# Centred rows of the first expert layer by products, epsilon as a third triple of the variance aggregate, and residual weights moved between queues

## The chip, the cores and the metric

The kernel runs on all 8 cores of one Trainium2 chip. Each core does an eighth of the rows on its own: core pairs share a batch entry, and no core waits for another. The time is that of the slowest core, in microseconds (us) on the device.

## What is computed

`x` is (4, 512, 128), `ctx` is (4, 32, 128). Four sublayers follow each other, each behind a layernorm without gain and offset, each with its residual:

```python
x = x + xattn0(_layernorm(x), ctx, ctx, Wq, bq, Wk, bk, Wv, bv, Wo, bo)   # 16 heads of 8, 32 keys
x = x + moe0(_layernorm(x), We, be, Wg, bg)       # 8 experts 128x128, softmax gate, top 2, renormalised
x = x + memory(ctx, _layernorm(x), conv_w, conv_b)  # a strided convolution and a shift of rows
x = x + moe1(_layernorm(x), w_router, w1, w2, w3)   # 8 experts, silu(x w1) * (x w3), then w2, top 2
```

with `_layernorm(x) = (x - mean) / sqrt(var + 1e-5)` over the 128 features. The gates pick the two largest logits, so products that lead to logits are made in two parts, high and low (a float32 rounded to the fast float32r format, and its remainder).

## The kernel before

Each core holds 256 rows as two tiles of 128, TAIL and HEAD, always in the order TAIL, HEAD (`ORDER`). There is no scheduler: each engine has a hand-written list of instructions, which it works through in order, and semaphores join the lists. So the order of the text within an engine's block is the order in time.

- **SyncE** issues the loads at the start in this order: x, keys, the attention pack (Wv, Wo), the pack of the first FFN, w1, w3, convolution weights, w2.
- **TensorE** (`pe`): a row of filler products (`keep_clock`) at the start, then keys, q, the row maxima, the scores by key chunk c (`scores`, `less_maxima`), the values (`values`, line 772), the output product into `ps_o` (`start_output` puts bias and residual there, line 789 adds attention times Wo), the transposes of the centred rows (line 799, in `transposed`), logits (lines 808 and 812), experts (three passes of 512 columns a half: high by high, high by low, low by high), the mix, the shift and convolution (`ps_moved`), and then the last FFN: 11 chunks of up-projection w1 and w3 (`first`), and behind them the down-projection (`second`). `first(0)` waits for the residual weights `w1_lo`, and ahead of its w3 half for `w3_lo`.
- **VectorE** (`dve`): `moments` (line 447) and `variance` (line 451) give mean and variance of a tile, `offset` (line 459) adds epsilon, `centre` (line 455) subtracts the mean, `x_low` (line 473) makes the low part of the transposed rows, `route` (lines 479 to 529) the gates, `mix` (line 629) sums half of the experts. `after(n)` makes VectorE wait for its own earlier result.
- **ScalarE** (`act`): `x_high` (line 341) makes high parts, `negate` (line 336) writes minus the high-rounded weight into the `lo` tiles of w1, w3 and w2, `exponentials`, half of the experts' weighting (line 394), the high parts of the weights, silu.
- **GpSimd** (`pool`): `deviation` (line 293) raises the variance to the power −0.5 (`rstd`), it makes low parts of the first FFN's weights (line 314) and of the hidden units (line 327), and issues three adding DMAs (lines 318 to 322) which read w1, w3 and w2 from memory once more and add them onto the negated values, so that `lo` becomes the remainder.

The four layernorms are numbered k = 0 to 3; `NORM = (1, 3)` are the two ahead of the expert layers. Only for those the centred rows, without the factor rstd, go through the logits; rstd is applied to the logits and to the gates. For k = 1 both tiles are scaled at once (`BY_TILE` holds the others). Two lines of the output stage, before:

```python
                pe.matmul(ps_o[t][:, 0:D], ones[:, :], bo, start=True, stop=False)
                pe.matmul(ps_o[t][:, 0:D], ident, x[:, t, :], start=False, stop=False)
```

Of the kernel before, what the change touches and what calls it, by code (L numbers as in the profile page):

```python
# [14 lines left out]
def block_program(nc, x_rows, key_pack, bias_rows, attn_pack, ffn0_pack, be, conv_pack, ctx_rows, w13_pack, w2_pack, out):  # L15
    f32 = mybir.dt.float32
    f32r = mybir.dt.float32r
    ALU = mybir.AluOpType
# [46 lines left out]
    SPLIT = 8  # L65
    ROUND_LAG = 2
# [4 lines left out]
    with es:  # L71
# [6 lines left out]
        def flat(v):  # L78
# [28 lines left out]
        bv, bo, conv_b = [rows[:, D * i:D * i + D] for i in range(3)]  # L107
        bg = rows[:, 3 * D:3 * D + E]
        attn_in = sb("attn_in", [P, 2 * D])
        Wv, Wo = [attn_in[:, D * i:D * i + D] for i in range(2)]  # L110
# [28 lines left out]
        bn = sb("bn", [P, LNS, TILES, 6])  # L139
        mean_var = sb("mean_var", [P, LNS, TILES, 2])  # L140
        var_eps = sb("var_eps", [P, LNS, TILES])
# [4 lines left out]
        xc = [sb(f"xc{k}", [P, TILES, D]) for k in range(2)]  # L146
# [18 lines left out]
        scaled, weight = sb("scaled", [P, TILES, E]), sb("weight", [P, TILES, E])  # L165
# [19 lines left out]
        ps_pv, ps_aT, ps_o = {HEAD: bank[2], TAIL: bank[3]}, {HEAD: bank[6], TAIL: bank[7]}, {HEAD: bank[4], TAIL: bank[5]}  # L185
        ps_xT = {HEAD: bank[0], TAIL: bank[1]}
        ps_bg = bank[3]
        ps_logits = [bank[2], bank[4]]
        ps_experts = {HEAD: [bank[4], bank[5]], TAIL: [bank[6], bank[7]]}
        ps_gate0T, ps_mix = bank[3], {HEAD: bank[0], TAIL: bank[1]}  # L190
        ps_convZ, ps_moved = bank[6], {HEAD: bank[3], TAIL: bank[2]}
# [15 lines left out]
        w1_negated, w3_negated, w2_negated = sem("w1_negated"), sem("w3_negated"), sem("w2_negated")  # L207
# [14 lines left out]
        centred = [sem(f"centred{k}") for k in range(2)]  # L222

        ffn0_hi_late, ffn0_lo, w1_hi, w1_lo, w3_hi, w3_lo = (sem(s) for s in (
            "ffn0_hi_late_s", "ffn0_lo_s", "w1_hi_s", "w1_lo_s", "w3_hi_s", "w3_lo_s"))
# [54 lines left out]
        def _(pool):  # L280
# [8 lines left out]
            def deviation(k):  # L289

                for n, at in enumerate([slice(t, t + 1) for t in ORDER] if k in BY_TILE else [slice(0, TILES)]):
                    pool.wait_ge(var_ready[k], n + 1)
                    pool.tensor_tensor(rstd[:, k, at], var_eps[:, k, at], minus_half[:, at], ALU.pow).then_inc(rstd_ready[k], 1)  # L293
# [18 lines left out]
                               ).then_inc(K_all_lo_ready, 1)  # L312
            pool.wait_ge(ffn0_hi_late, 1)
# [7 lines left out]
            pool.wait_ge(w2_negated, 2)  # L321
            pool.dma_start(w2_p[lo][:, :], w2_pack[:, 0:P * SPLIT], accum_op=ALU.add).then_inc(w2_lo, 16)
            deviation(2)
            deviation(3)
            for c in range(SPLIT):
                pool.wait_ge(hidden_hi, c + 1)
                pool.tensor_tensor(hidden_p[lo][:, c, :], hidden[:, c, :], hidden_p[hi][:, c, :].bitcast(f32), ALU.subtract  # L327
                                   ).then_inc(hidden_lo, 1)

        @block.scalar  # L330
        def _(act):
# [6 lines left out]
            def x_high(k):  # L338
                for t in ORDER:
                    act.wait_ge(xT_psum[k], turn(t))  # L340
                    act.activation(xT_p[k][hi][:, cols(t)], ps_xT[t][:, 0:P], ACT.Copy).then_inc(xT_hi[k], 1)
# [35 lines left out]
            for t in ORDER:  # L377
                act.wait_ge(aT_psum, turn(t))
                act.activation(aT[:, t, :], ps_aT[t][:, 0:P], ACT.Copy).then_inc(aT_ready, 1)
            negate(w1_p[lo], w13_in[:, 0, :], PIECES[1], w1_negated)  # L380
            act.wait_ge(ld_w3, 16)
            negate(w3_p[lo], w13_in[:, 1, :], PIECES[1], w3_negated)
            x_high(0)
            negate(w3_p[lo], w13_in[:, 1, :], PIECES[0], w3_negated)
            act.wait_ge(ld_w2, 16)
            negate(w2_p[lo], w2_in, slice(P * SPLIT // 2, P * SPLIT), w2_negated)
            exponentials(0)
            negate(w2_p[lo], w2_in, slice(0, P * SPLIT // 2), w2_negated)

            act.wait_ge(weight_ready, 1)  # L390
            for t in ORDER:
                act.wait_ge(expert_psum, 2 * turn(t))
# [16 lines left out]
            high_part(w2_p, w2_in, slice(0, P * SPLIT), w2_hi)  # L409
# [22 lines left out]
        def _(dve):  # L432
# [13 lines left out]
            def moments(k, v, t):  # L446
                return step(dve.bn_stats(bn[:, k, t, :], v))  # L447

            def variance(k, t, made):
                after(made)  # L450
                return step(dve.bn_aggr(mean_var[:, k, t, :], bn[:, k, t, :]))

            def centre(layer, v, t):

                dve.tensor_scalar(xc[layer][:, t, :], v, mean_var[:, NORM[layer], t, 0:1], None, ALU.subtract  # L455
                                  ).then_inc(centred[layer], 1)

            def offset(k, tiles):
                dve.tensor_scalar(var_eps[:, k, tiles], mean_var[:, k, tiles, 1], EPS, None, ALU.add).then_inc(var_ready[k], 1)  # L459

            def deviation(k, v, t):
                after(variance(k, t, moments(k, v, t)))
                offset(k, slice(t, t + 1))
# [6 lines left out]
            def x_low(k):  # L470
                for t in ORDER:
                    dve.wait_ge(xT_hi[k], turn(t))
                    dve.tensor_tensor(xT_p[k][lo][:, cols(t)], ps_xT[t][:, 0:P], xT_p[k][hi][:, cols(t)].bitcast(f32),
# [5 lines left out]
            def route(k):  # L479
# [33 lines left out]
                n = step(dve.reciprocal(inv[k][:, :], total[k][:, :]))  # L513
                if k == 0:

                    after(chosen)
                    m = step(dve.tensor_tensor(scaled[:, :, :], picked[k][:, :, :], bc(rstd[:, NORM[k], :]), ALU.mult))
                    after(n)
                    dve.tensor_tensor(gate[k][:, :, :], picked[k][:, :, :], bc(inv[k][:, :]), ALU.mult).then_inc(gate_ready[k], 1)
                    after(m)  # L520
# [488 lines left out]
```

## Time and profile before

| | us |
|---|---|
| median of 3 runs | 45.57 |
| lowest, highest | 45.45, 46.97 |
| the profiled execution | 45.52 |
| its span on the slowest core (core 5) | 43.7 |
| its spans on the eight cores | 43.0 to 43.7 |
| busy on that core: TensorE | 39.3 |
| VectorE | 30.8 |
| ScalarE | 26.8 |
| GpSimd | 17.1 |

The span runs from the first to the last instruction of a core; what lies between it and the run's time is start and end. Busy times say how full an engine is, not what bounds the kernel: fillers count as busy too. What bounds it is read from the chain of waits that ended last, stretch by stretch.

### The profile page before, as it was taken

The page shows a single profiled execution, that of the slowest core. Times are in us where ns is not written, and L with a number is a line of the kernel's source. Part 1 is how long each engine was busy: PE and PEld are TensorE (multiplying, and loading weights), DVE is VectorE, ACT ScalarE, POOL GpSimd, SP SyncE. Part 2 cuts the span into 40 slices and gives each one's busy share as a digit, 9 for nine tenths or more (in the row PEclk, how much of TensorE's full clock was granted, in tenths as well). Part 3 has the DMA queues.
Part 4 walks back from the last instruction along what each step waited for, and adds up shares of the span by engine and source line. Part 5 has one row for each costly group of instructions (what it writes and reads, how often), then busy time and mean ns, then how long its engine had stood idle before and what let it go on. Part 6 is the DMA issues. An engine that isn't in the chain of part 4 may idle for free.

```text
span 43.7 us, 850 instructions; the slowest of 8 cores (43.0 to 43.7 us)
## 1 busy us (share of the span) xinstructions
PE 39.3 (90%) x268; PEld 35.7 (82%) x268; DVE 30.8 (71%) x133; ACT 26.8 (61%) x68; POOL 17.1 (39%) x33
## 2 busy tenths in 40 slices
PE   0999998999999999999999998999999999999600
PEld 0999895979998879878997984999999999989200
DVE  2878584999053778999987698795379999983000
ACT  3950556045963959659992994459757898830300
POOL 4772609000092029944023455000006999970000
PEclk9999999999999999999999999999999999999999
DMA  0296879999998510009899999990000000000011
GB/s 0 68 206 139 113 263 240 290 299 314 300 316 300 229 38 0 0 5 144 178 211 211 216 196 214 217 202 11 0 7 0 15 0 0 0 0 0 0 54 66
DMA packets 1798, 5.53 MB, mean 127 GB/s; under 512 B 225, under 2 KB 770, under 8 KB 1794
## 3 DMA queue, kind: packets, MB, share of 16 engines
q1 hardware_dynamic: 1360, 3.52, 29.5%
q0 software_dynamic: 432, 1.97, 23.4%
q8 instruction: 2, 0.03, 0.3%
q14 instruction: 2, 0.02, 0.1%
q10 hardware_dynamic: 2, 0.00, 0.0%
HBM read 5.35 MB, written 0.13 MB: 125 GB/s over the span
## 4 chain that ended last, share of the span: by engine, by line
PE 65%; DVE 22%; issue 3%; ACT 2%; POOL 1%; DVEq 0%
PE bank L697 10%; PE bank L707 10%; PE bank L701 9%; PE bank L698 9%; DVE mixed L629 5%; PE bank L772 4%; DVE bn L447 3%; PE bank L919 3%; DVE xc L455 2%; PE bank L727 2%; PE bank L745 2%; PE bank L718 2%; PE bank L799 1%; DVE x L635 1%; DVE xn L467 1%
## 5 line engine op out<-in xcount | busy, mean ns | idle before, releaser
L327 POOL TENSOR_TENSOR hidden_lo<-hidden,hidden_hi 128x256 fp32r<-128x256 f32 x8 | 5.8, 740 | 6.4 <-ACT hidden_hi L427 6.2
L707 PE MATMUL bank<-idle_operand 128*128 128x256 f32 x31 | 7.2, 380 | 1.2 <-DVE idle_operand L532 1.2
L293 POOL TENSOR_TENSOR rstd<-var_eps,minus_half 128x1 f32<-128x1 f32 (+1 forms) x7 | 4.0, 572 | 8.3 <-DVE var_eps L459 8.3
L707 PEld LDWEIGHTS bank<-idle_operand 128*128 128x128 f32 x31 | 6.0, 270 | 1.2 <-DVE idle_operand L532 1.2
L697 PE MATMUL bank<-x1T_hi,w_hi 128*128 128x256 f32 x22 | 6.5, 294 | 0.0
L701 PE MATMUL bank<-x1T_lo,w_hi 128*128 128x256 f32 x22 | 6.3, 285 | 0.0
L698 PE MATMUL bank<-x1T_hi,w_lo 128*128 128x256 f32 x22 | 6.2, 281 | 0.0
L676 DVE TENSOR_TENSOR gated<-bank,silu_h 128x256 f32<-128x256 f32 x11 | 4.5, 420 | 1.0 <-ACT silu_h L417 0.6
L682 DVE TENSOR_TENSOR hidden<-bank,gated 128x256 f32<-128x256 f32 x11 | 4.5, 416 | 0.7 <-PE bank L935 0.7
L697 PEld LDWEIGHTS bank<-x1T_hi,w_hi 128*128 128x128 f32 x22 | 4.1, 188 | 0.1
L336 ACT ACTIVATE w_lo<-w_in 128x768 fp32r<-128x768 f32 (+2 forms) x6 | 4.2, 732 | 0.0
L701 PEld LDWEIGHTS bank<-x1T_lo,w_hi 128*128 128x128 f32 x22 | 4.1, 188 | 0.0
L698 PEld LDWEIGHTS bank<-x1T_hi,w_lo 128*128 128x128 f32 x22 | 4.1, 188 | 0.0
L427 ACT ACTIVATE hidden_hi<-hidden 128x256 fp32r<-128x256 f32 x8 | 3.4, 419 | 1.3 <-DVE hidden L682 1.3
L417 ACT ACTIVATE silu_h<-bank 128x256 f32<-128x256 f32 x11 | 4.0, 368 | 0.0
L333 ACT ACTIVATE w_hi<-w_in 128x768 fp32r<-128x768 f32 (+2 forms) x5 | 3.9, 830 | 0.0
L314 POOL TENSOR_TENSOR ffn_lo<-ffn_in,ffn_hi 128x528 fp32r<-128x528 f32 x1 | 1.3, 1314 | 4.4 <-ACT ffn_hi L333 4.4
L394 ACT ACTIVATE weighted<-bank,weight 128x128 f32<-128x128 f32 x8 | 2.2, 356 | 0.5 <-DVE weight L521 0.5
L697 PE MATMUL bank<-hidden_hi,w_hi 128*128 128x256 f32 x8 | 2.3, 293 | 0.0
L701 PE MATMUL bank<-hidden_lo,w_hi 128*128 128x256 f32 x8 | 2.2, 281 | 0.0
L698 PE MATMUL bank<-hidden_hi,w_lo 128*128 128x256 f32 x8 | 2.2, 280 | 0.0
L835 PE MATMUL bank<-weighted,diagonals 128*128 128x128 f32 x16 | 2.1, 275 | 0.0
(175 smaller groups left out, 102.1 us busy)
## 6 DMA issues: line engine op xcount, KB each, us to landing
w_in<-w_pack SPq DMA_DIRECT2D x3, 704.0 KB, 10.5
w_lo<-w_pack POOLq DMA_DIRECT2D x2, 704.0 KB, 9.0
ffn_in<-ffn_pack SPq DMA_DIRECT2D x1, 520.0 KB, 6.6
w_lo<-w_pack POOLq DMA_DIRECT2D x1, 512.0 KB, 11.1
conv_w<-conv_pack SPq DMA_DIRECT2D x1, 256.0 KB, 11.0
keys_in<-key_pack SPq DMA_DIRECT2D x1, 145.0 KB, 3.3
x<-x_rows SPq DMA_DIRECT2D x1, 128.0 KB, 2.5
attn_in<-attn_pack SPq DMA_DIRECT2D x1, 128.0 KB, 3.1
```

Source lines behind the costliest of these rows:

```text
L293: pool.tensor_tensor(rstd[:, k, at], var_eps[:, k, at], minus_half[:, at], ALU.pow).then_inc(rstd_ready[k], 1)
L327: pool.tensor_tensor(hidden_p[lo][:, c, :], hidden[:, c, :], hidden_p[hi][:, c, :].bitcast(f32), ALU.subtract).then_inc(hidden_lo, 1)
L333: act.activation(part[hi][:, at], whole[:, at], ACT.Copy).then_inc(ready, 1)
L336: act.activation(low[:, at], whole[:, at], ACT.Copy, scale=-1.0).then_inc(ready, 1)
L417: act.activation(silu_h[:, c, :], h_bank(c, 0), ACT.Silu).then_inc(silu_ready, 1)
L427: act.activation(hidden_p[hi][:, c - ROUND_LAG, :], hidden[:, c - ROUND_LAG, :], ACT.Copy).then_inc(hidden_hi, 1)
L676: dve.tensor_tensor(gated[:, c, :], h_bank(c, 1), silu_h[:, c, :], ALU.mult).then_inc(gated_ready, 1)
L682: dve.tensor_tensor(hidden[:, c, :], ps_gate, gated[:, c, :], ALU.mult).then_inc(hidden_ready, 1)
L697: pe.matmul(o, lhs[hi], rhs[hi], start=start, stop=False)
L698: pe.matmul(o, lhs[lo], rhs[hi], start=False, stop=False)
L701: return pe.matmul(o, lhs[hi], rhs[lo], start=False, stop=stop)
L707: pe.matmul(free_bank[:, 0:S], idle_operand[:, 0:P], idle_operand[:, :], start=True, stop=True)
```

## The change

- Centred rows of norm 1: instead of subtracting the mean on VectorE from the finished output and transposing that, TensorE builds the transposed centred rows at once, in its own bank, from inputs centred beforehand: x + bo less its mean (`xc_bo`) times the identity, plus `Wo_centred` times the attention. `Wo_centred`, `bo_centred` and `xc_bo` are new VectorE steps.
- The bias bo comes as 128 equal rows with the attention pack (64 KB more), GpSimd adds it to x (`x_bo`), and `start_output` is one product a tile, placed ahead of `less_maxima`. `values` does all chunks of TAIL, then all of HEAD.
- Epsilon: `bn` has nine elements instead of six. The last three are written once, (0, 0, 128·eps), and the aggregate reads them as a third triple (count, mean, sum of squares). `offset` and `var_eps` are gone; rstd is made from the aggregate's own output.
- The copies of x1 move from VectorE to ScalarE. The early low part of the first FFN's weights moves from VectorE to GpSimd. The low part of w2 is made by two GpSimd subtractions behind `deviation(3)`; its two negations on ScalarE and its adding DMA go, and w2's high part is made in two pieces.
- On ScalarE `x_high(0)` moves ahead of w1's second negation; w3's two negations change places, with `exponentials(0)` between them.
- Of the fillers around the centred transposes (6 and 3) one stays. The first pass of TAIL's first half of the experts moves between the logit products. `route(0)` makes its weights in two steps, one a tile, with one step less in all. Banks are dealt out anew.

```diff
-        bn = sb("bn", [P, LNS, TILES, 6])
+        bn = sb("bn", [P, LNS, TILES, 9])
@@ gpsimd
-                    pool.tensor_tensor(rstd[:, k, at], var_eps[:, k, at], minus_half[:, at], ALU.pow).then_inc(rstd_ready[k], 1)
+                    pool.wait_ge(var_ready[k], n + 1 if k in BY_TILE else TILES)
+                    pool.tensor_tensor(rstd[:, k, at], mean_var[:, k, at, 1], minus_half[:, at], ALU.pow).then_inc(rstd_ready[k], 1)
...
+            pool.tensor_tensor(x_bo[:, :, :], x[:, :, :], bo_all[:, :].unsqueeze(1).broadcast_to([P, TILES, D]), ALU.add
+                               ).then_inc(x_bo_ready, 1)
+            pool.wait_ge(ffn0_hi_early, 1)
+            pool.tensor_tensor(ffn0_p[lo][:, PIECES0[0]], ffn0_in[:, PIECES0[0]], ffn0_p[hi][:, PIECES0[0]].bitcast(f32),
+                               ALU.subtract).then_inc(ffn0_lo, 1)
...
-            pool.wait_ge(w2_negated, 2)
-            pool.dma_start(w2_p[lo][:, :], w2_pack[:, 0:P * SPLIT], accum_op=ALU.add).then_inc(w2_lo, 16)
             deviation(2)
             deviation(3)
+            for n, at in enumerate(PIECES2):
+                pool.wait_ge(w2_hi, n + 1)
+                pool.tensor_tensor(w2_p[lo][:, at], w2_in[:, at], w2_p[hi][:, at].bitcast(f32), ALU.subtract).then_inc(w2_lo, 1)
@@ scalar
+            x_high(0)
             negate(w1_p[lo], w13_in[:, 0, :], PIECES[1], w1_negated)
+            act.wait_ge(var_ready[1], TILES)
+            for t in ORDER:
+                act.activation(x1[:, t, :], ps_o[t][:, 0:D], ACT.Copy).then_inc(x1_ready, 1)
             act.wait_ge(ld_w3, 16)
+            negate(w3_p[lo], w13_in[:, 1, :], PIECES[0], w3_negated)
+            exponentials(0)
             negate(w3_p[lo], w13_in[:, 1, :], PIECES[1], w3_negated)
-            x_high(0)
-            negate(w3_p[lo], w13_in[:, 1, :], PIECES[0], w3_negated)
-            act.wait_ge(ld_w2, 16)
-            negate(w2_p[lo], w2_in, slice(P * SPLIT // 2, P * SPLIT), w2_negated)
-            exponentials(0)
-            negate(w2_p[lo], w2_in, slice(0, P * SPLIT // 2), w2_negated)
@@ vector
-                return step(dve.bn_aggr(mean_var[:, k, t, :], bn[:, k, t, :]))
+                dve.bn_aggr(mean_var[:, k, t, :], bn[:, k, t, :]).then_inc(var_ready[k], 1)
-                dve.tensor_scalar(var_eps[:, k, tiles], mean_var[:, k, tiles, 1], EPS, None, ALU.add).then_inc(var_ready[k], 1)
...
+                    for t in ORDER:
+                        dve.scalar_tensor_tensor(weight[:, t, :], picked[k][:, t, :], inv[k][:, t:t + 1],
+                                                 rstd[:, NORM[k], t:t + 1].broadcast_to([P, E]), ALU.mult, ALU.mult
+                                                 ).then_inc(weight_ready, 1)
...
+            dve.memset(bn[:, :, :, 6:8], 0.0)
+            dve.memset(bn[:, :, :, 8:9], D * EPS)
...
+            dve.tensor_reduce(sums[:, 0:1], bo_all[:, :], AX.X, ALU.add)
+            n = step(dve.tensor_reduce(sums[:, 1:2], Wo, AX.X, ALU.add))
+            after(n)
+            without_mean(bo_centred[:, :], bo_all[:, :], 0)
+            without_mean(Wo_centred[:, :], Wo, 1)
+            dve.wait_ge(centred_inputs, 1)
+            for t in ORDER:
+                dve.scalar_tensor_tensor(xc_bo[:, t, :], x[:, t, :], mean_var[:, 0, t, 0:1], bo_centred[:, :],
+                                         ALU.subtract, ALU.add).then_inc(centred_inputs, 1)
...
-                centre(0, ps_o[t][:, 0:D], t)
-            offset(1, slice(0, TILES))
+                deviation(1, ps_o[t][:, 0:D], t)
+            x_low(0)
             dve.wait_ge(bg_psum, 1)
-            bias_copied = step(dve.tensor_copy(bg_all[:, :], ps_bg[:, 0:E]))
-            x_low(0)
-            for t in ORDER:
-                dve.tensor_copy(x1[:, t, :], ps_o[t][:, 0:D]).then_inc(x1_ready, 1)
@@ tensor
+            def start_output(t):
+                pe.matmul(ps_o[t][:, 0:D], ident, x_bo[:, t, :], start=True, stop=False)
+            def start_centred(t):
+                pe.wait_ge(centred_inputs, 2 + turn(t))
+                pe.matmul(ps_xT[0][t][:, 0:P], xc_bo[:, t, :], ident, start=True, stop=False)
...
+            attention_transposed(TAIL)
+            start_centred(TAIL)
+            start_centred(HEAD)
+            attention_transposed(HEAD)
+            end_output(TAIL)
+            end_centred(TAIL)
+            end_output(HEAD)
+            end_centred(HEAD)
...
-            keep_clock(bank[7], 6)
-            transposed(0, xc[0], centred[0])
-            keep_clock(bank[7], 3)
+            keep_clock(bank[2], 1)
```

`end_output` is line 789 as before; `end_centred` adds `Wo_centred` times the transposed attention into `ps_xT[0]`. `deviation` on VectorE is now moments and aggregate only.

## Rows read from the trace of the kernel before

**Rows 1.** The page's first line: span of the slowest core
```profile
span 43.7 us, 850 instructions; the slowest of 8 cores (43.0 to 43.7 us)
```

**Rows 2.** Chain that ended last, in time order: start us, us, what
```profile
9.79 0.09 issue
...
10.94 1.74 PE bank L772 x16
...
12.99 0.22 PE bank L768 x2
...
14.06 0.29 ACT aT L379
...
14.39 0.50 PE bank L789 x2
...
16.32 0.36 PE bank L707 x3
16.68 0.39 PE bank L808 x4
...
17.39 0.37 DVE logits L488 x2
...
19.48 2.00 DVE mixed L629 x8
...
28.00 0.36 PE bank L697
```

**Rows 3.** Timeline of VectorE, 12 to 17 us: start, us, what [idle before]
```profile
12.50 0.26 DVE L596 RECIPROCAL rden<-bank 128x16 f32<-128x16 f32 x1 [1.65 <-PE bank L772]
12.79 0.29 DVE L598 TENSOR_TENSOR attn<-bank,rden 128x128 f32<-128x128 f32 x1
...
16.27 0.69 DVE L473 TENSOR_TENSOR x0T_lo<-bank,x0T_hi 128x128 fp32r<-128x128 f32 x2 [0.19 <-ACT x0T_hi L341]
```

**Rows 4.** Timeline of VectorE, the aggregate and epsilon step of norm 2
```profile
22.20 0.18 DVE L451 BATCH_NORM_AGGREGATE mean_var<-bn 128x2 f32<-128x6 f32 x1
22.42 0.15 DVE L459 TENSOR_SCALAR var_eps<-mean_var 128x1 f32<-128x1 f32 x1
```

**Rows 5.** Timeline of TensorE, 28 to 29 us: the first product with w3
```profile
28.52 0.28 PE L697 MATMUL bank<-x1T_hi,w_hi 128*128 128x256 f32 x1
```

**Rows 6.** Timeline of GpSimd, whole span
```profile
12.09 1.31 POOL L314 TENSOR_TENSOR ffn_lo<-ffn_in,ffn_hi 128x528 fp32r<-128x528 f32 x1 [4.38 <-ACT ffn_hi L333]
16.09 0.70 POOL L293 TENSOR_TENSOR rstd<-var_eps,minus_half 128x2 f32<-128x2 f32 x1 [2.69 <-DVE var_eps L459]
16.74 1.04 POOL L318 DMA_DIRECT2D w_lo<-w_pack  x1
17.68 1.01 POOL L320 DMA_DIRECT2D w_lo<-w_pack  x1
...
32.87 0.74 POOL L327 TENSOR_TENSOR hidden_lo<-hidden,hidden_hi 128x256 fp32r<-128x256 f32 x1 [5.96 <-ACT hidden_hi L427]
```

**Rows 7.** Tile w_lo: issue to landing of its three DMAs, core 5, core 0
```profile
DMA to landing us min/median/max: 7.8/10.3/11.1
...
DMA to landing us min/median/max: 6.7/9.1/10.0
```

**Rows 8.** Windows: stretch, us, busy by engine, granted clock, DMA share, GB/s
```profile
26.00:28.00 2.00, 1.83 (x14) 1.36 (x12) 1.52 (x8) 1.23 (x4) 0.55 (x1) 1.00 1.01 203
```

**Rows 9.** Timelines of VectorE and GpSimd where both are active, and one not
```profile
2.50 0.41 DVE L548 COPY V_aug<-key_head_mask 128x16 f32<-128x16 f32 x1
2.68 0.20 POOL L303 MEMSET place_conv<- 128x128 f32 x1
...
10.69 0.16 DVE L590 CAST expert_rows<-expert_mask 128x128 fp32r<-128x128 f32 x1
...
26.45 0.28 DVE L668 TENSOR_SCALAR xn<-xc,rstd 128x128 f32<-128x128 f32 x1
```

**Rows 10.** Timeline of TensorE, 1 to 5 us: the fillers at the start
```profile
1.19 3.57 PE L707 MATMUL bank<-idle_operand 128*128 128x256 f32 x15 [1.19 <-DVE idle_operand L532]
```

## Prediction: what bounds the kernel, what each part costs, and the sum

> **What bounds the kernel now.** I read the spans of the cores first: the slowest is core 5, 43.7 us, and all eight lie within 0.7 us [rows 1]; its granted clock is 1.00 throughout, in the stretch shown too [rows 8]. Everything below is on core 5. The profiled execution took 45.52 us, so 1.8 us lie around the span; it stands 0.05 us under the median of the three runs (45.57), and the sum is made against 45.52. Next came the chain of work that ended last. It falls in three stretches. Up to 14.9 us it runs mostly through TensorE [rows 2]. From the end of the attention's output product at 14.89 to the first product of the last FFN at 28.00 it is a relay: VectorE, TensorE and ScalarE hand one tile to each other, with 2.00 us of mixing by VectorE in the middle (line 629) [rows 2]. From 28.00 on TensorE has its queue full to the last product. So a step that disappears before 28 us brings the last FFN forward by its own length, if everything that FFN needs is there. That last condition made me look at the DMA landings: the timeline of GpSimd, which issues the residual weights w1_lo and w3_lo, and then when they land [rows 7, 8].
>
> **Change, up to attention's output.** The three-fold aggregate drops the epsilon step before each rstd. In norm 0 that brings nothing: TensorE goes from the key product straight into the transposes, and xn of the first tile is there before it.
> start_output moves in front of less_maxima with one product a tile instead of two. A product of this kind is two instructions, 0.22 us (line 768) [rows 2], two tiles 0.44; the 0.09 of waiting at 9.79 absorbs part, so less_maxima and values come 0.35 us later (values at 11.29). GpSimd's x_bo starts behind K_all_lo and, at the 0.74 of a 128x256 step [rows 6], is there a full microsecond before TensorE asks: hidden.
> values, 16 instructions in 1.74 us, end at 13.04. TAIL's half now goes first and ends near 12.2. HEAD's attention follows the last value product by 0.58 (12.50 to 13.08 for a tile [rows 3]), so 13.66. TensorE meanwhile does TAIL's transpose and the two start_centred products (0.12 + 0.44) by 13.60. Before, HEAD's transpose was kept back by start_output and reached ScalarE at 14.06; now it is 13.66 + 0.04 + 0.31 = 14.01. From there to the end of HEAD's output product was 14.89 − 14.06 = 0.83 [rows 2], so 14.84 now: the two edits cancel, −0.05.
> The new VectorE steps (two sums, four three-operand steps, 0.2 to 0.3 us each) follow line 590. The subtraction of line 586 has left to GpSimd, and with it these steps run from about 10.2 (expert_rows at 10.69 [rows 9], less the subtraction's 0.7, plus its own length) to 11.8, inside what was 1.65 us of idleness before 12.50 [rows 3]. Without that cover they would cost up to their length, 1.6 us.
>
> **Centred rows by products.** This is the largest term. Before, 14.89 was followed by moments, aggregate, centre, transpose, high part, low part; HEAD's low part ended at 16.96 (16.27 + 0.69) [rows 3]. Now end_centred follows end_output by 0.22: 15.06. ScalarE's high part of HEAD takes 15.10 to 15.43; VectorE does HEAD's moments and aggregate to 15.38, then TAIL's and HEAD's low part, to 15.87: 1.09 earlier. x1 went to ScalarE, so VectorE is free at once. TensorE has the bias product and one filler (0.12 each, the filler's length), four logit products (0.39), first_pass (0.24, two fillers' width) and by 15.95 the last two logit products, 16.2 with their latency. route starts at 16.3 instead of 17.39 [rows 2]: −1.1. Its rstd comes at about 15.42 + 0.70 = 16.12 and is just in time [rows 6]. ScalarE has x_high, w1's second negation (0.7), two copies (0.5), w3's first negation (0.7) by 17.2, when the exponential is due.
> Behind inv, route had three steps with a wait between the first and the last; now all three start as soon as inv is there: −0.08 (an estimate, one wait's length). mix starts at 18.3. TensorE ends HEAD's first half at 18.1, so mix does not wait.
>
> **The other normalisations.** An epsilon step costs 0.22 us from aggregate to the next start: 22.20 to 22.42 [rows 4]. In norm 2 the next step, x2 of HEAD, also needs TensorE's mix product, which was done about 0.1 us before it was used, so I take −0.13 there; in norm 3, where HEAD's step stands between aggregate and rstd, the whole 0.22. Together 1.1 + 0.08 + 0.13 + 0.22 = 1.53 us by the first product of the last FFN: 28.00 becomes 26.5.
>
> **What is late next: w3_lo.** TensorE first needs it at 28.52 [rows 5]. w1_lo is issued at 16.74 and lands after 7.8 us, w3_lo at 17.68 and lands after 10.3, at 27.98; w2_lo after 11.1 [rows 6, 7]. The slack is 0.54. The three share a queue and its rate is flat, 203 GB/s from 26 to 28 us with the DMA engines fully busy [rows 8]; w3_lo is 704 KB behind 704 KB, so it lands at a fixed time after w1_lo's issue, 27.98 − 16.74 = 11.24, and w2_lo, behind it, does not slow it. Removing w2_lo (512 KB) therefore gives it nothing. w1_lo's issue waits for rstd (16.12) and for w1's second negation, now behind x_high(0), 15.35 + 0.7 = 16.05. So issue 16.12, landing 27.36. w3_lo's own issue moves to 18.0, since its second negation now stands behind exponentials(0); that is before w1_lo's data is through (23.9 at the old 7.8), so the queue has no gap. TensorE would ask for it at 28.52 − 1.53 = 27.0 and gets it at about 27.4: of 1.53 us, 0.4 stay in a new wait. Net −1.13, 45.52 − 1.13 = 44.4 us. The bounds are no wait (44.0) and the second rival below (45.3); I take the flat rate, since the queue was never empty in the rows.
> w2_lo is now two GpSimd subtractions of 128x512. The nearest row is 128x528 in 1.31 [rows 6]: 2.6 us behind the last rstd, 25.4 to 28.0. Its first use is beyond 33 us: hidden, and so is it from GpSimd's next work, which began at 32.87 [rows 6]. ScalarE loses two negations there and gains only the extra piece of w2_hi. The attention pack grows by 64 KB, about 0.2 us of the load queue; the tightest load behind it is the first FFN's, which VectorE took up without waiting; 0.2 more there lies inside the idleness before 12.50.
>
> **Rivals.**
> *Uncapped.* On other cores w3_lo took less: on core 0 the landings are 6.7, 9.1 and 10.0 after issue [rows 7], w3_lo at 26.7. If the core that ends last lands like that one, all 1.53 are kept: 44.0. For it: a spread of over 1 us between two cores with nearly the same issue. Against it: the slowest of eight cores counts, so one late landing is enough.
> *w3_lo is late by its own issue.* If its 10.3 us run from its own issue and not from w1_lo's, it lands at 18.0 + 10.3 = 28.3: TensorE resumes at 28.3 instead of 28.52, gain 0.2, 45.3 us. Against it: w1_lo alone needs 7.8; the lower bound is 18.0 + 7.8 = 25.8. I take 27.4, from the flat rate.
> *GpSimd and VectorE hold each other up.* A VectorE copy of 16 elements took 0.41 us and ended at 2.91, when GpSimd's memset had ended at 2.88; one of 128 elements took 0.16 at 10.69 with GpSimd idle [rows 9]. The change puts 1.3 us subtractions beside VectorE's expert_rows copy (slack 0.45) and beside route(1). If route(1) waits for the second one (until 28.0), its gates come at about 29.6 and TensorE asks for them at 29.4: 0.2 more, up to 1.3 if two waits fall in it: 44.6 to 45.5. Against it: a VectorE scaling at 26.45 ran in 0.28 beside GpSimd's power and 0.29 without it [rows 9], though that power is one element a row.
> The Trainium skill, SBUF — State Buffer, "Who interferes with whom", says that a VectorE instruction with two SBUF inputs and a GpSimd one that reads SBUF wait for each other whole; the copy of 16 elements agrees with an exclusive hold, and no row shows the two-input case. By that rule alone the sum would be about 44.6.
> *Slower: the clock falls.* Eight of nine fillers around the centred transposes go; the granted clock has been 1.00, but the products show two speeds. Filler products took 3.57/15 = 0.238 us at the start [rows 10] and 0.36/3 = 0.12 at 16.32 [rows 2], so a slow TensorE doubles. It decides if TensorE is slow for the twelve 512-column passes (two fillers each, 0.23): +2.8 less 0.6 of slack, and 45.52 − 1.1 + 2.2 = 46.6. Against it: the new products fill the gap the fillers stood in; TensorE's longest idle stretch from 13 to 16.2 is about 0.3.
> *No change.* The relay may gain only the epsilon steps, if the low parts wait for something I missed: 45.52 − 0.4 = 45.1.
>
> **How the numbers follow.** Capped at w3_lo, 44.15 to 44.75: 0.42. Uncapped, 43.8 to 44.15: 0.20. w3_lo by its own issue, or GpSimd and VectorE holding each other up, 44.75 to 45.4: 0.22. No change, 44.9 to 45.4: 0.09. Slower: 0.07. About 2% is what a measurement of this kernel can tell from no change; that bound below is 44.66. Of the capped case about nine tenths lie under it (0.38), with the uncapped 0.20 and a little of the third: faster 0.60, same 0.33, slower 0.07. The range 43.9 to 45.2 leaves out a part of the uncapped, the top of the third and fourth, and the slower case, some 0.2 together.
>
> **What would show it.** On the slowest core: less_maxima about 0.35 later; HEAD's output product ending at 14.8 to 14.9; route at 16.3; mix at 18.3; w1_lo issued at 16.1 and w3_lo at 18.0; w3_lo landing near 27.4 and TensorE waiting for it, some 0.4, before the second group of products of the last FFN; then 15.2 us to the end as before. Wrong if route starts after 16.8, if w3_lo lands after 27.8, or if filler or expert products take twice their time.

## The result, and the profile after

The changed kernel took 46.38 us in its profiled execution and 47.29 in the median of six runs (46.38 to 49.92); the kernel before, on the same chip, 45.60. The ratio of the comparable runs is 1.023, 95% interval 1.017 to 1.029: the change is slower, by about 1 us. Forecast were 44.4 us, with a range of 43.9 to 45.2, and a gain of 2.6%. In nearly every kernel of this study, the one before too, single cores are now and then 1 to 3 us late from the start, so the ratios compare each kernel's fastest executions, those within about 1.5% of its best. Where a span is called a median, it is that over all cores of all recorded executions of a kernel.

The spans of the changed kernel's profiled execution, core by core:

```profile
core 0: 44.6 us, clock 0.962
core 3: 43.0 us, clock 1.000
core 4: 43.0 us, clock 1.000
core 5: 43.5 us, clock 1.000
core 7: 42.8 us, clock 1.000
```

Two groups stand out: cores at a granted clock of 1.000 with 42.8 to 43.5 us, under the 43.0 to 43.7 of before [rows 1], and cores at 0.96 with 44.2 to 44.6. One core of the second kind in an execution is enough to lose. The page of core 0 shows where its clock falls:

```profile
PE 39.5 (89%) x262; PEld 36.3 (81%) x262; DVE 31.3 (70%) x129; ACT 26.3 (59%) x69; POOL 20.9 (47%) x36
...
PE   0999998999999999999999909999999999999600
...
PEclk9999999999999999999999999555999999999999
```

Over seven recorded executions of the changed kernel, 20 of 56 cores had a mean clock under 0.98; of the kernel before it was 2 of 256. A slice is 1.1 us, and the three at 5 begin at 27.9: the start of the last FFN runs at half of the full clock, 1.2 instead of 2.4 GHz. Its products show it. Core 0's timeline of VectorE, GpSimd and TensorE around the last normalisation and the start of the last FFN:

```profile
14.97 0.20 DVE L465 BATCH_NORM_AGGREGATE mean_var<-bn 128x2 f32<-128x9 f32 x1
16.12 0.36 DVE L498 SCALAR_TENSOR_TENSOR logits<-bank,rstd,bg_all 128x8 f32<-128x8 f32 x2 [0.52 <-PE bank L834]
18.23 0.60 DVE L635 SCALAR_TENSOR_TENSOR mixed<-bank,weight,x 128x128 f32<-128x128 f32 x2
...
24.98 1.64 DVE L672 TENSOR_SCALAR xn<-xc,rstd 128x128 f32<-128x128 f32 x2
25.27 2.48 POOL L336 TENSOR_TENSOR w_lo<-w_in,w_hi 128x512 fp32r<-128x512 f32 x2
26.53 0.28 DVE L674 COPY x<-bank 128x128 f32<-128x128 f32 x1
26.67 0.33 PE L913 MATMUL bank<-diagonals,xn 128*128 128x128 f32 x1 [1.03 <-DVE xn L672]
27.34 0.29 DVE L483 TENSOR_TENSOR x1T_lo<-bank,x1T_hi 128x128 fp32r<-128x128 f32 x1 [0.33 <-ACT x1T_hi L353]
...
28.28 0.41 PE L702 MATMUL bank<-x1T_hi,w_lo 128*128 128x256 f32 x1
28.50 0.41 PE L705 MATMUL bank<-x1T_lo,w_hi 128*128 128x256 f32 x1
```

The last two products start 0.22 us apart; at full clock (core 4) it is 0.12. The two scalings took 0.28 and 0.29 before (the first is in [rows 9]). Now the second, HEAD's, starts at 25.33 and takes 1.29 in the chain of waits: it ends when the first of GpSimd's two subtractions (2.48/2 = 1.24, from 25.27) ends. TensorE, which had its fillers behind it, idles until 26.67, 1.03 us. All eight cores show this hold and this idle time; on four of them the clock falls, on core 0 at about 27.7, 1 us after TensorE has resumed. Not every VectorE step is held: beside GpSimd's second subtraction, from 26.51 to 27.75, the steps that read a bank of TensorE's results ran at their usual 0.28 and 0.29. The windows of core 0 and, below, of core 4 (columns as in [rows 8]) are alike up to 28 us but for the clock:

```profile
26.00:28.00 2.00, 1.31 (x8) 1.20 (x9) 1.62 (x7) 0.31 (x2) 1.75 (x2) 0.92 0.00 0
28.00:30.00 2.00, 2.00 (x11) 2.00 (x11) 1.45 (x12) 1.74 (x3) 0.00 (x0) 0.50 0.00 0
```

```profile
26.00:28.00 2.00, 1.34 (x10) 1.23 (x10) 1.59 (x8) 0.28 (x2) 1.73 (x2) 1.00 0.01 0
28.00:30.00 2.00, 2.00 (x21) 1.98 (x19) 1.44 (x12) 1.76 (x3) 0.00 (x0) 1.00 0.00 0
```

From 28 to 30 us core 0 has 11 products, core 4 has 21. The cost is the 1.6 us between their spans.

The landings of the two residual weights are the third reading. Core 5, tile w_lo, and its TensorE timeline:

```profile
L329 POOL DMA_DIRECT2D w_lo<-w_pack x1: 1057/1057/1057, 15.8 to 15.8; - x1
L331 POOL DMA_DIRECT2D w_lo<-w_pack x1: 879/879/879, 17.9 to 17.9; - x1
...
DMA to landing us min/median/max: 6.6/8.4/10.3
```

```profile
27.12 0.39 PE L701 MATMUL bank<-x1T_hi,w_hi 128*128 128x256 f32 x1
...
28.23 0.39 PE L701 MATMUL bank<-x1T_hi,w_hi 128*128 128x256 f32 x1 [0.40 <-DMA w_lo<-w_pack]
```

With two transfers the three numbers are w1_lo's landing, the mean, and w3_lo's. On core 5 w3_lo lands 10.3 after 17.9, at 28.2, which is where TensorE's wait of 0.40 ends; it waits even behind the hold. On core 0, issued at 18.16, it took 8.6:

```profile
DMA to landing us min/median/max: 6.8/7.7/8.6
```

### The profile page after: what moved, and what is told of

It reads as the page before. It is cut to its first block, busy times and chain, and to the rows that moved or that the text cites. A ratio compares the mean times of both kernels' runs of the same rounds, so it can differ in the third digit from the quotient of the medians.

```text
span 44.6 us, 843 instructions; the slowest of 8 cores (42.8 to 44.6 us)
## 1 busy us (share of the span) xinstructions
PE 39.5 (89%) x262; PEld 36.3 (81%) x262; DVE 31.3 (70%) x129; ACT 26.3 (59%) x69; POOL 20.9 (47%) x36
## 4 chain that ended last, share of the span: by engine, by line
PE 81%; DVE 9%; issue 2%; POOL 1%; ACT 1%
PE bank L701 11%; PE bank L705 10%; PE bank L702 10%; PE bank L711 10%; PE bank L783 4%; PE bank L863 4%; PE bank L949 3%; DVE xn L672 3%; PE bank L841 2%; PE bank L822 2%; PE bank L726 2%; PE bank L842 2%; PE bank L731 2%; PE bank L801 1%; DVE bn L461 1%
## 5 line engine op out<-in xcount | busy, mean ns | idle before, releaser
L297 POOL TENSOR_TENSOR rstd<-mean_var,minus_half 128x1 f32<-128x1 f32 (+1 forms) x7 | 4.0, 570 | 6.6 <-DVE mean_var L465 6.6
L711 PE MATMUL bank<-idle_operand 128*128 128x256 f32 x23 | 6.0, 410 | 1.2 <-DVE idle_operand L541 1.2
L701 PE MATMUL bank<-x1T_hi,w_hi 128*128 128x256 f32 x22 | 7.0, 319 | 0.0
L705 PE MATMUL bank<-x1T_lo,w_hi 128*128 128x256 f32 x22 | 6.9, 314 | 0.0
L711 PEld LDWEIGHTS bank<-idle_operand 128*128 128x128 f32 x23 | 4.9, 294 | 1.2 <-DVE idle_operand L541 1.2
L701 PEld LDWEIGHTS bank<-x1T_hi,w_hi 128*128 128x128 f32 x22 | 4.8, 220 | 0.1
L705 PEld LDWEIGHTS bank<-x1T_lo,w_hi 128*128 128x128 f32 x22 | 4.8, 218 | 0.0
L702 PEld LDWEIGHTS bank<-x1T_hi,w_lo 128*128 128x128 f32 x22 | 4.7, 215 | 0.0
L348 ACT ACTIVATE w_lo<-w_in 128x768 fp32r<-128x768 f32 (+1 forms) x4 | 3.2, 792 | 0.0
L336 POOL TENSOR_TENSOR w_lo<-w_in,w_hi 128x512 fp32r<-128x512 f32 x2 | 2.5, 1258 | 0.0
```

The source lines that it names most:

```text
L297: pool.tensor_tensor(rstd[:, k, at], mean_var[:, k, at, 1], minus_half[:, at], ALU.pow).then_inc(rstd_ready[k], 1)
L701: pe.matmul(o, lhs[hi], rhs[hi], start=start, stop=False)
L702: pe.matmul(o, lhs[lo], rhs[hi], start=False, stop=False)
L705: return pe.matmul(o, lhs[hi], rhs[lo], start=False, stop=stop)
L711: pe.matmul(free_bank[:, 0:S], idle_operand[:, 0:P], idle_operand[:, :], start=True, stop=True)
```

## The experiments

The theories to be told apart. **H**: a GpSimd subtraction holds VectorE's step until it ends, TensorE idles, and that idleness brings the clock down. **C**: the clock falls because eight fillers are gone. **L** or **W**: w3_lo is late. Numbers of lines below are those of each kernel.

**e1_w2_after_xn.** The changed kernel with one wait:

```diff
+            pool.wait_ge(xn_ready[NORM[1]], TILES)
             for n, at in enumerate(PIECES2):
```

> The changed kernel with one wait more: GpSimd starts its two subtractions for w2_lo only when both tiles of xn of norm 3 are done. Theory H (GpSimd's subtraction, which starts as rstd of HEAD is done, holds VectorE's scaling of HEAD until it ends, TensorE then idles for 1.03 us, and this idleness is what lets the granted clock fall on some cores): the scaling of HEAD takes 0.3 instead of 1.3, the idleness of 1.03 us goes, no core shows a granted clock under 1.00 behind 26 us, spans of 42.0 to 42.8 us, the time 44.0 to 44.6. Rival C (the clock falls because eight fillers are gone, or for a reason of its own): the scaling is short, but cores at 0.96 stay, and the time stays above 45.4. Rival L (the late w3_lo sets the end anyway): clean clocks, but the time only falls to 44.7 to 45.3, with TensorE waiting for w3_lo on most cores.

44.86 us, ratio 0.984 (0.981 to 0.988); no core of 32 under 0.98, median span 42.8. One wait took the kernel from 2.3% slower to 1.6% faster. The hold at the scaling is gone, but the timeline of core 0 shows where it went:

```profile
24.65 0.64 DVE L673 TENSOR_SCALAR xn<-xc,rstd 128x128 f32<-128x128 f32 x2
25.37 2.52 POOL L337 TENSOR_TENSOR w_lo<-w_in,w_hi 128x512 fp32r<-128x512 f32 x2 [0.40 <-DVE xn L673]
26.45 0.24 DVE L505 MAX8 logits<-logits 128x8 f32<-128x8 f32 x2
26.72 1.20 DVE L508 TENSOR_TENSOR below<-logits 128x20 f32<-128x20 f32 x1
...
29.54 0.38 PE L962 MATMUL bank<-diagonals,gate_hilo 128*16 128x128 f32 x2 [0.83 <-DVE gate_hilo L538]
```

A step over 20 elements took 1.20 us: until 27.92, where GpSimd's second subtraction ends at 27.89. So the gates are late, and TensorE waits 0.83 for them, on four other cores 0.33 to 0.63. The step just before it, L505, ran beside the same subtractions and was not held. The time is 0.3 above what H expected and inside rival L's range, and L has its part: on three cores TensorE waits 0.22 to 0.47 us for w3_lo. C falls as the main cause: the fillers are missing here too, and the clock stays.

**e2_fillers_in_gap.** The changed kernel, TensorE kept busy through the hold:

```diff
                 pe.transpose(ps_xT[1][t][:, 0:P], xn[NORM[1]][:, t, :], ident).then_inc(xT_psum[1], 1)
+                if t == TAIL:
+                    keep_clock(bank[7], 9)
```

> The changed kernel with nine fillers of 128x256 between the two transposes of xn of norm 3, where TensorE idled for 1.03 us; the hold itself is left. Theory H with idleness as the cause of the clock's fall: the scaling of HEAD still takes 1.3 us, all cores at 1.00, spans of 42.8 to 43.5, the time 44.6 to 45.3, about 1.3 to 1.8 us less than the changed kernel's. Rival C (the clock falls whatever TensorE does there): cores at 0.96 stay, the time stays at 46.4 or more.

One run of the four can be compared, 45.34, a little above the expected range, so there is no interval; median span 43.1. The two scalings still take 1.66 together, and no core of 32 shows the 0.96 of the fall behind them. So, with the hold left as it was, it is TensorE's idleness that brings the clock down. With the clock kept, the hold's 1 us takes most of what the rest of the change gains: 43.1 against 43.4 of before. Two cores of 32 showed 0.927 all the same, from another place. Core 2: chain, GpSimd, TensorE, windows:

```profile
11.42 1.57 DVE xc_bo L606 x2
```

```profile
11.52 1.33 POOL L325 TENSOR_TENSOR ffn_lo<-ffn_in,ffn_hi 128x528 fp32r<-128x528 f32 x1 [0.44 <-ACT ffn_hi L345]
```

```profile
13.55 0.33 PE L797 MATMUL bank<-diagonals,attn 128*128 128x128 f32 x1 [1.27 <-DVE attn L614]
```

```profile
14.00:15.00 1.00, 1.00 (x9) 0.95 (x9) 0.21 (x1) 0.47 (x2) 0.00 (x0) 0.79 0.61 244
15.00:16.00 1.00, 1.00 (x7) 1.00 (x6) 0.60 (x4) 0.28 (x1) 0.00 (x0) 0.50 0.14 48
```

The same pattern a second time: the new centred inputs (two steps, 0.53 elsewhere) meet GpSimd's second subtraction for the first FFN's weights, TensorE idles 1.27, and half the clock holds up to about 21 us. In the changed kernel two of 56 cores stood at 0.894 with a span of 48.1 us, about the loss of both falls together (0.07 and 0.04; no trace of them was kept). The first of these subtractions holds bo_centred every time, on all eight cores of the changed kernel, but there VectorE has slack. Core 0 of the changed kernel:

```profile
9.49 1.55 POOL L322 TENSOR_TENSOR ffn_lo<-ffn_in,ffn_hi 128x512 fp32r<-128x512 f32 x1 [1.25 <-DVE ffn_hi L588]
9.82 0.28 DVE L599 TENSOR_REDUCE sums<-attn_in 128x1 f32<-128x128 f32 x1
10.32 0.87 DVE L595 SCALAR_TENSOR_TENSOR bo_centred<-sums,attn_in 128x128 f32<-128x128 f32 x1
```

The sum at 9.82 ran beside it at its usual length; bo_centred takes 0.28 when it runs alone.

**e3_w2_after_gates.** The subtractions behind the last gates:

```diff
+            pool.wait_ge(gate_ready[1], 1)
             for n, at in enumerate(PIECES2):
```

> The changed kernel with the two subtractions for w2_lo put behind the last gates of route(1), so that no GpSimd work at all stands beside route(1). Against e1 it shows whether the subtractions hold up route's small two-input steps. If they do (the rule on two-input steps): the last gate step ends 0.3 to 1.3 us earlier than in e1, and TensorE may wait less for the gates, the time up to 0.5 under e1. If they do not: the gates come at the same time as in e1 within 0.1 us, and the time is that of e1, 44.0 to 44.6. The subtractions would then run at about 28.5 to 31, still ahead of the first use of w2_lo near 31.5; if they are too late, TensorE waits there and the time is 0.2 to 0.5 above e1.

Ratio 0.980 (0.967 to 0.993), best run 44.43, median span 42.4 against e1's 42.8; one core of 32 stood at 0.962. `below` is back to 0.18:

```profile
27.04 0.18 DVE L508 TENSOR_TENSOR below<-logits 128x20 f32<-128x20 f32 x1
...
28.52 0.18 DVE L538 TENSOR_TENSOR gate_hilo<-gate,gate_hilo 128x16 fp32r<-128x16 f32 x1
```

The hold of `below` cost 0.4 of median span; the two ratios' intervals overlap. What remains is w3_lo: 0.94 us on core 2, as TensorE's timeline there says:

```profile
27.86 0.39 PE L702 MATMUL bank<-x1T_hi,w_hi 128*128 128x256 f32 x1 [0.94 <-DMA w_lo<-w_pack]
```

**e4_before_w2_subtract.** The converse: the kernel before with the w2 part alone.

```diff
-            pool.dma_start(w2_p[lo][:, :], w2_pack[:, 0:P * SPLIT], accum_op=ALU.add).then_inc(w2_lo, 16)
...
+            for n, at in enumerate(PIECES2):
+                pool.wait_ge(w2_hi, n + 1)
+                pool.tensor_tensor(w2_p[lo][:, at], w2_in[:, at], w2_p[hi][:, at].bitcast(f32), ALU.subtract).then_inc(w2_lo, 1)
```

> The kernel before with the w2 part of the change alone: its adding DMA and its two negations go, w2's high part comes in two pieces, and two GpSimd subtractions stand behind the last rstd. Theory H: the same hold appears without any of the other parts: the scaling of HEAD (line 668 before) takes 1.3 instead of 0.29, TensorE idles about 1 us ahead of its last transpose, some cores fall under 1.00, and the time is 1.0 us over before where the clock holds (46.6) and up to 48.5 where it falls. Rival (the hold needs the other parts' timing): the scaling stays at 0.3 and the time is that of before, 45.5 within 0.3.

48.09 us in the median of five, 47.48 at best. 26 of 40 cores under 0.98, at 0.96; the others at 44.3 to 44.8, 1 us over before. Core 0:

```profile
26.52 1.28 DVE L669 TENSOR_SCALAR xn<-xc,rstd 128x128 f32<-128x128 f32 x1 [0.21 <-POOL rstd L294]
...
27.85 0.33 PE L800 MATMUL bank<-diagonals,xn 128*128 128x128 f32 x1 [1.16 <-DVE xn L669]
```

The w2 part alone brings a loss larger than that of the whole change: all nine fillers stand in this kernel, and the clock falls more often than in the changed one.

**e7_w2_quarter_pieces.** How long does a hold last? Each subtraction of the changed kernel cut in two:

```diff
+                half = (at.stop - at.start) // 2
+                for at in (slice(at.start, at.start + half), slice(at.start + half, at.stop)):
```

> The changed kernel with each of the two subtractions for w2_lo cut into two of 128x256 (0.74 us each); start, data and everything else as in the change. It asks how long a hold lasts. Theory H, one instruction (VectorE waits until the instruction that runs on GpSimd ends, and comes next): the scaling of HEAD is released after about 0.7 instead of 1.25, TensorE idles about 0.5 instead of 1.03, fewer cores fall under 1.00, the time 45.3 to 46.2. Rival (VectorE waits until GpSimd's queue of such work is empty): the scaling is released no earlier than now or later, 1.3 to 2.9 us, time 46.4 or more.

Core 1:

```profile
25.02 1.09 DVE L674 TENSOR_SCALAR xn<-xc,rstd 128x128 f32<-128x128 f32 x2
25.31 2.78 POOL L338 TENSOR_TENSOR w_lo<-w_in,w_hi 128x256 fp32r<-128x256 f32 x4
27.52 0.61 DVE L509 TENSOR_TENSOR below<-logits 128x20 f32<-128x20 f32 x1
...
26.17 0.33 PE L915 MATMUL bank<-diagonals,xn 128*128 128x128 f32 x1 [0.49 <-DVE xn L674]
```

HEAD's scaling (1.09 less the 0.35 of TAIL's) is through at 26.11; the first piece ends at 25.31 + 2.78/4 = 26.0. A hold lasts as long as the one instruction that runs. TensorE idles 0.49 instead of 1.03, and one core of 32 fell to 0.96; another stood at 0.927, the size of the earlier fall. The time did not follow: 46.52, ratio 1.019 (1.012 to 1.026), above the expected range. In two of the runs compared a single core at full clock took 44.6 to 44.8 us (the one with a kept trace was late from the start), and in the third one fell to 0.962. The cores at full clock gained nothing either: their median is 42.9, as in the changed kernel. The 0.5 us gained at the scaling is spent later, as `below` is now held too (0.61).

**e6_epsilon_step_back.** The price of the third triple, on e3:

```diff
-                dve.bn_aggr(mean_var[:, k, t, :], bn[:, k, t, :]).then_inc(var_ready[k], 1)
+                after(step(dve.bn_aggr(mean_var[:, k, t, :], bn[:, k, t, 0:6])))
+                dve.tensor_scalar(var_eps[:, k, t:t + 1], mean_var[:, k, t:t + 1, 1], EPS, None, ALU.add).then_inc(var_ready[k], 1)
```

> The kernel of e3 with epsilon added in a step of its own again (aggregate of six elements, own wait, addition into a tile of its own). It prices the third triple: by the prediction's term, 0.13 in norm 2 and 0.22 in norm 3, so xn of HEAD in norm 3 ends 0.35 later than in e3 and clean spans are 0.2 to 0.4 longer (w3_lo's wait may absorb part). Rival (the step is hidden behind TensorE's convolution and the other tile): xn ends within 0.1 of e3.

Median span 42.8 against e3's 42.4; one run can be compared, 45.42. On core 0 the stretch from the start of the mix to the first scaling takes 7.18 us against 6.75 in e3. The triple is worth 0.4 us, at the upper end of what was expected. The aggregate itself grew from 0.18 [rows 4] to 0.20.

**e5_w3_in_halves.** e3 with w3_lo's transfer in two pieces:

```diff
+            for n, at in enumerate(PIECES):
+                pool.wait_ge(w3_negated, n + 1)
+                pool.dma_start(w3_p[lo][:, at], w13_pack[:, EH + at.start:EH + at.stop], accum_op=ALU.add).then_inc(w3_lo_part[n], 16)
```

> The kernel of e3 with w3_lo's adding DMA issued in two pieces, each behind its own negation, and TensorE waiting for the second piece only at the chunk that needs it. In e3 TensorE waited 0.2 to 0.94 us for w3_lo on three cores of eight. Theory W (that wait is what is left of the gain, and it makes the spread of the cores): no core waits for w3_lo, the first piece lands by about 25.5, all clean cores at 41.7 to 42.4 us, the time 43.9 to 44.3. Rival (the landing is set by the load of the DMA engines, so that the smaller transfers bring nothing): waits of the same size stay and the time is that of e3, 44.4 to 44.9.

No core waits for w3_lo; median span 41.8, 0.6 under e3. One run can be compared, 44.20. Not all of the 0.6 is that wait: from the first product of the last FFN to the end the median core takes 15.7 us against 16.0 in e3, so 0.3 of it, and on the core with the longest wait 1.2; the rest lies ahead of that product. The edit changed two things, the time of issue and the size of the piece, and the landings on core 2 tell them apart (KB, us from issue to landing):

```profile
w_lo<-w_pack POOLq DMA_DIRECT2D x1, 704.0 KB, 7.1
w_lo<-w_pack POOLq DMA_DIRECT2D x1, 384.0 KB, 7.9
w_lo<-w_pack POOLq DMA_DIRECT2D x1, 320.0 KB, 8.5
```

They were issued at 15.8, 16.9 and 17.9. The first piece of w3_lo lands at 24.8 and the second at 26.4, 10.6 us after w1_lo's issue. Over the eight cores the second lands 10.9 after it in the median; the undivided w3_lo of the changed kernel landed 11.0 after it. So issuing the first piece 1 us earlier did not bring the whole in sooner. What helps is that TensorE can start on the first piece, which is there 9.3 after w1_lo's issue.

**e8_w2_by_dma_late and e9_dma_late_w3_halves.** The changed kernel with w2_lo by its DMA again, issued behind the last rstd, and the same with w3_lo in two pieces:

```diff
             deviation(3)
+            pool.wait_ge(w2_negated, 2)
+            pool.dma_start(w2_p[lo][:, :], w2_pack[:, 0:P * SPLIT], accum_op=ALU.add).then_inc(w2_lo, 16)
```

> The changed kernel with w2's residual made by the adding DMA as in the kernel before, but issued behind the last rstd, and its two negations on ScalarE behind the experts' weighting: everything of the change but the two GpSimd subtractions. Theory H: the scaling of HEAD takes 0.3, the step below of route(1) takes 0.2 (it took 1.20 in e1), clocks at 1.00, the time 44.0 to 44.6, as e3. w2_lo is issued at about 25.3 and lands by 31. Rival (the rest of the change is itself a loss that e3's late start hid): 45.4 or more. If w2_lo lands after 31.5 TensorE waits there, up to 0.5.

> The kernel of e8 with w3_lo's DMA in two pieces as in e5. If both causes add up as theories H and W say, it is the best of all: no GpSimd arithmetic beside VectorE's last normalisation and route, no wait for w3_lo, the time 43.8 to 44.3. If the w2 DMA behind the other three is late, TensorE waits for w2_lo near 31.5, and the time is 44.4 or more.

e8: ratio 0.982 (0.974 to 0.990), best 44.51, median span 42.45, like e3: everything of the change but the w2 part is a gain. It still had 3 cores of 80 under 0.98, one at 0.962 and two at 0.92, the size of the earlier fall. From the start of the mix to the first scaling it takes 6.97 us on core 0, e3 takes 6.75; that ScalarE's two extra negations cost this 0.2 is likely and not shown. e9: 44.25 us, 0.973 (0.953 to 0.993), median span 42.2, no core of 32 under 0.98.

**e10_inputs_first and e11_dma_late_inputs_first.** The second hold removed, on e5 and on e9: the block of the centred inputs moved.

```diff
+            dve.wait_ge(ld_attn, 16)
+            dve.tensor_reduce(sums[:, 0:1], bo_all[:, :], AX.X, ALU.add)
...
             dve.wait_ge(ld_ffn0, 16)
             dve.tensor_copy(ffn0_p[hi][:, PIECES0[0]], ffn0_in[:, PIECES0[0]]).then_inc(ffn0_hi_early, 1)
```

> The kernel of e5 with VectorE's steps for the centred inputs put ahead of its wait for the first FFN's weights, so that they stand before GpSimd's subtractions of these weights and not beside them. In the change bo_centred took 0.87 instead of 0.28 on cores where it met GpSimd's first subtraction, and where the weights landed late the two xc_bo steps took 1.57 beside the second. Theory H (holds there too): bo_centred takes 0.3, the steps end by 10.5, no execution shows a clock of 0.92 or less, and clean spans are 0 to 0.2 shorter than e5's 41.8: the time 43.7 to 44.2 where nothing else disturbs. Rival (they were covered, as the prediction had it): spans as in e5.

> The same edit on the kernel of e9 (w2_lo by its adding DMA behind the last rstd, w3_lo in two pieces). Expected as in e9, whose clean spans were 42.2, less 0 to 0.2: the time 43.9 to 44.2; faster than the kernel before by 2.5 to 4 per cent. By the theory e10 is 0.2 to 0.4 ahead of it, since ScalarE's two extra negations and the later scaling of xn are not there.

e10: 43.87, 43.96 and 44.09 in the three runs compared (each of the three others had one or two late cores; median of all six 44.89), ratio 0.967 (0.960 to 0.973). e11: 44.29, ratio 0.971 (0.966 to 0.977). Of 96 cores none is under 0.98. Median spans are 42.0 and 42.2, e5's and e9's within 0.2: the covered steps cost nothing in most executions, as the prediction had it. The rows of core 1 of e10 below show bo_centred free of the hold. That the rare falls went with it is not shown: in the changed kernel and the eight variants of it without this edit, 7 of 360 cores fell by that size, which would make two among 96, and none can be luck.

```profile
9.46 0.29 DVE L591 SCALAR_TENSOR_TENSOR bo_centred<-sums,attn_in 128x128 f32<-128x128 f32 x1
...
11.91 0.26 DVE L615 RECIPROCAL rden<-bank 128x16 f32<-128x16 f32 x1 [0.60 <-PE bank L786]
```

## Why the prediction was wrong

The relay was costed nearly right, up to HEAD's last scaling. Forecast (on core 5's times) and measured on core 0: route at 16.3, 16.12; mix at 18.3, 18.23; HEAD's output product ending at 14.84, its moments begun at 14.64; w1_lo issued at 16.12, 16.07; w3_lo at 18.0, 18.16; HEAD's scaling begun at 26.94 − 1.54 = 25.40, 25.33. Cores start up to 0.7 us apart, so medians over the eight say more: route starts at 17.27 before, 15.86 in the changed kernel and 16.05 in e3, so the centred products gave 1.2 to 1.4, forecast 1.1. Epsilon: from the start of the mix to HEAD's scaling it is 7.46 before and 7.10 in the changed kernel, 0.36 for a forecast of 0.35. The small term for the weights (−0.08) did not come: route to mix took 2.09 before and takes 2.11. From route's start to the first product of the last FFN it took 10.59 before; 10.2 was forecast, e3 without the hold took 10.26, the changed kernel 11.24.

**The step that failed** is "w2_lo is now two GpSimd subtractions … 25.4 to 28.0 … hidden". It looked for who needs w2_lo and for what GpSimd does next, and found nothing until about 33 us. It did not look at what VectorE does while they run. They start in the same moment as VectorE's scaling of HEAD, because one rstd releases both, and that scaling is on the path. The prediction put this at nothing. Measured: 1.29 instead of 0.30, so 1.0 of the 1.5 us gained is given back (11.24 against e3's 10.26), and the clock's fall behind it takes 1.6 more on the cores that it strikes.

**The rival on holds** had the mechanism and the wrong place. It priced `expert_rows` and route(1), 0.2 to 1.3 us. `below` was indeed held 1.2 us in e1, but the first victim was the scaling, which the prediction had set aside by its row at 26.45: 0.28 beside GpSimd's power. That row could not rule the hold out, as the power reads one element a row. In the runs a hold comes with large GpSimd instructions: 128x512 and 128x528, and half as long with 128x256 (e7). And it takes only some VectorE steps. Held were the scaling, `below`, bo_centred and xc_bo, which read only SBUF, the memory in which tiles lie; a bank is a part of the other memory, into which TensorE writes. Not held were the steps that read a bank (0.28 and 0.29 in the changed kernel), the sums over a row (0.28) and the search for the largest eight (0.24 for two, e1). Rows on record pointed there: the two VectorE steps at 12.50 and 12.79, both reading a bank, kept 0.26 and 0.29 [rows 3] beside GpSimd's 1.31 at 12.09 [rows 6].

The Trainium skill, SBUF — State Buffer, "Who interferes with whom", says that a VectorE instruction with two SBUF inputs and a GpSimd one that reads SBUF wait for each other whole. By that rule `below` is held, and e1 agrees (1.20 us, ended with GpSimd's instruction). The same section says that a scaling like L672, which has one SBUF tensor as input, can enter a two-port mode and then contends as well; the trace shows it held, and cannot show its mode.

**The rival "the clock falls"** had the price of the wrong stretch and the wrong trigger. The missing fillers did not bring it down by themselves. The eight kernels without them and without the hold at the scaling (e1, e3, e5, e6, e8 to e11) show 3 cores of 336 at 0.96, no more often than the kernel before (2 of 256), and two more at 0.92; e4, with all the fillers, shows 26 of 40. An idle TensorE did, after 1.03 to 1.27 us, not each time. The slower side was given 0.07, and for another reason; the result fell there.

**The late w3_lo** was right as a mechanism. On core 5 TensorE waited 0.40 us for it, which is the forecast's figure by luck, since it comes behind a hold of 1 us and w3_lo landed at 28.2 instead of 27.4. Without the hold, in e3, three cores wait 0.20, 0.59 and 0.94. The flat rate holds for the median core: from w1_lo's issue to w3_lo's landing it was 10.9 before and 11.0 in the changed kernel, forecast 11.24, although w3_lo's own issue came 2.1 instead of 0.9 us behind w1_lo's. From its own issue it fell from 9.95 to 8.9, so the second rival's rule, a fixed time from its own issue, fails there, though core 5 alone fits it, with 10.3 both times. What the forecast lacked is the spread between cores: 10.6 to 12.4 in one execution. Why core 5's took 1.7 longer than core 0's stays open.

## What to carry to other kernels

Before work is moved to GpSimd because nobody needs its result soon, read what VectorE does in that stretch: a large GpSimd instruction can hold a VectorE step until it ends, and a common release (here one rstd) makes the two meet every time. Here this struck steps that read only SBUF, though not all of these, and none that read a bank. One wait that lets the critical step pass first was worth nearly 4% here (1.023 to 0.984). Give an engine pair whose work shares a release an order by hand, and keep fillers where TensorE's idleness depends on another engine's luck: where the clock fell, 1 us of idle time cost 1.6 us more behind it. If TensorE waits for a large transfer of which it needs one part first, send that part as a transfer of its own.

## What the runs showed that was not expected

A VectorE step over 20 elements took 1.20 us (e1) and 0.61 with GpSimd's instruction half as long (e7). The clock is at one half for about 3 us once it has fallen (three slices of 1.1 us), and how often it falls went with the idle time: 26 of 40 cores after 1.16 us (e4), 20 of 56 after 1.03, one of 32 after 0.49 (e7). Why only some cores of one execution fall, with the same idle time on all eight, stays open. The clock that the profile gives does not show everything: on core 4 of e1, 1.5 us behind the others, TensorE did 11 products from 8 to 10 us where core 0 did 20, and the clock stands at 1.00 for both. Two transfers of about half the size made no core wait where one transfer made three wait, up to 0.94 us, though the last byte came no sooner.
